# Seven deformable layers: where the hat weights are computed, which queues carry the first offsets, and how often semaphores are cleared

**Profiler page.** One profiled execution on the slowest core, in us unless ns is written; L12 is line 12 of the kernel. 1 busy time (PEld: TensorE's weight loads), 2 busy tenths in 40 slices (PEclk: granted clock), 3 DMA queues, 4 the chain that ended last, 5 costly groups with the idle time before them and its releaser, 6 DMA issues. The chain is left out here.

```text
span 4408.1 us, 87610 instructions
## 1 busy us (share of the span) xinstructions
PE 3289.6 (75%) x37253; PEld 2391.6 (54%) x37253; DVE 2627.3 (60%) x3451; ACT 2171.5 (49%) x3130; POOL 252.6 (6%) x457
## 2 busy tenths in 40 slices
PE   1188884402578987898789878987898789878986
PEld 0055553001235776567666756675667566756675
DVE  5989895575975554456455545554555455545554
ACT  1145454001004666566556655665566556655665
POOL 0000000001011100110011001100110011001100
PEclk7588886756789999999899989998999899989998
DMA  4000001052003311321132114211321132113211
GB/s 118 0 2 2 2 2 41 11 123 60 0 12 94 75 46 31 86 64 46 38 98 65 48 32 100 65 49 36 77 73 46 31 77 73 46 31 96 72 46 39
DMA packets 154671, 226.45 MB, mean 51 GB/s; under 512 B 124268, under 2 KB 128752, under 8 KB 137808
## 3 DMA queue, kind: packets, MB, share of 16 engines
q1 hardware_dynamic: 140816, 185.09, 16.6%
q0 software_dynamic: 13440, 35.40, 3.5%
HBM read 158.12 MB, written 24.83 MB: 42 GB/s over the span
## 5 line engine op out<-in xcount | busy, mean ns | idle before, releaser
L493 PE MATMUL a_lg_ps<-a_rmat,a_strings 96*128 96x512 f32 x256 | 166.4, 799 | 63.8 <-ACT a_strings L425 45.1
L450 ACT COPY a_pt<-a_turn_ps 128x512 f32<-128x512 f32 x128 | 69.2, 587 | 188.2 <-PE a_turn_ps L504 188.2
L1659 DVE TENSOR_TENSOR e3s_wta<-e3s_hats 128x640 f32<-128x640 f32 x204 | 153.9, 820 | 8.4 <-PE e3s_turn_ps L1460 8.4
L1659 DVE TENSOR_TENSOR e5s_wta<-e5s_hats 128x640 f32<-128x640 f32 x204 | 153.7, 821 | 8.3 <-PE e5s_turn_ps L1460 8.3
L1659 DVE TENSOR_TENSOR e6s_wta<-e6s_hats 128x640 f32<-128x640 f32 x204 | 153.8, 820 | 8.0 <-PE e6s_turn_ps L1460 8.0
L1564 ACT COPY e6s_wsel<-e6s_turn_ps 120x1024 f32<-120x1024 f32 x136 | 136.3, 1021 | 44.2 <-PE e6s_turn_ps L1460 44.1
L1659 DVE TENSOR_TENSOR e4s_wta<-e4s_hats 128x640 f32<-128x640 f32 x204 | 154.0, 821 | 6.2 <-PE e4s_turn_ps L1460 6.2
L1564 ACT COPY e3s_wsel<-e3s_turn_ps 120x1024 f32<-120x1024 f32 x136 | 136.0, 1020 | 43.7 <-PE e3s_turn_ps L1460 43.6
L1564 ACT COPY e2s_wsel<-e2s_turn_ps 120x1024 f32<-120x1024 f32 x136 | 136.2, 1021 | 43.3 <-PE e2s_turn_ps L1460 43.3
L1564 ACT COPY e1s_wsel<-e1s_turn_ps 120x1024 f32<-120x1024 f32 x136 | 135.9, 1020 | 43.8 <-PE e1s_turn_ps L1460 43.7
L1564 ACT COPY e4s_wsel<-e4s_turn_ps 120x1024 f32<-120x1024 f32 x136 | 136.1, 1021 | 43.3 <-PE e4s_turn_ps L1460 43.0
(11 more groups left out here) (650 smaller groups left out, 7978.4 us busy)
## 6 DMA issues: line engine op xcount, KB each, us to landing
b_wb<-pixel_weights_scratch SPq DMA_DIRECT2D x36, 512.0 KB, 19.8
e0s_win<-windows_scratch SPq DMA_DIRECT2D x51, 320.0 KB
e4s_win<-windows_scratch SPq DMA_DIRECT2D x51, 320.0 KB
e1s_win<-windows_scratch SPq DMA_DIRECT2D x51, 320.0 KB
e2s_win<-windows_scratch SPq DMA_DIRECT2D x51, 320.0 KB
e5s_win<-windows_scratch SPq DMA_DIRECT2D x51, 320.0 KB
e6s_win<-windows_scratch SPq DMA_DIRECT2D x51, 320.0 KB
e3s_win<-windows_scratch SPq DMA_DIRECT2D x51, 320.0 KB
```

The lines of the kernel that those rows point to most:

```text
L450: act.copy(pt[:, 4 * k:4 * k + 4, :], turn_ps[:, k % 2, :].rearrange("p (m n) -> p m n", n=P)).then_inc(turned_copied, 1)
L493: pe.matmul(lg_ps[:, e % 2, :], strings[0:96, e * P:(e + 1) * P], rmat[0:96, e * CH:(e + 1) * CH], start=True, stop=True).then_inc(lg_read ...
L1659: step = dve.tensor_tensor(view(to, a * 40, [[WIN, m], [Q, WR], [1, Q]]), view(hat, 0, [[HATS, m], [1, WR], [0, Q]]), view(hat, WR + Q * a ...
```

**Starting point.**

| what | us |
|---|---|
| median of 3 runs (4402.01 to 4411.08) | 4410.71 |
| profiled execution, its time / its span | 4410.28 / 4408.1 |
| PE busy (share of the span) | 3289.6 (75%) |
| DVE busy | 2627.3 (60%) |
| ACT busy | 2171.5 (49%) |
| mean granted TensorE clock | 0.874 |
| DVE waits for ACT's hats, layer 4 (16 waits) | 129.6 |
| PE `select` waits for ACT's weight copies, layer 4 (36 waits) | 29.8 |

**Computes.**

```python
def _layer(x, ow, ob, dw, g, b):
    offset = _conv2d(x, ow, ob)             # 18 channels: dy, dx of 9 taps
    y = _deform_conv2d(x, offset, dw)       # bilinear samples at the shifted places, then 9 taps x 32x32
    mean = y.mean(axis=(0, 2, 3))
    var = y.var(axis=(0, 2, 3))
    yn = (y - mean[None, :, None, None]) * lax.rsqrt(var + EPS)[None, :, None, None]
    return jax.nn.relu(g[None, :, None, None] * yn + b[None, :, None, None])
...
sampled = corner(y0i, x0i, (1 - ly) * (1 - lx)) + corner(y0i, x0i + 1, (1 - ly) * lx) \
        + corner(y0i + 1, x0i, ly * (1 - lx)) + corner(y0i + 1, x0i + 1, ly * lx)
```

**Patch.** The hats leave ScalarE: VectorE makes them right after `shift`, as min(-d, d) by one scalar_tensor_tensor and then max(0, 1 + that) by one tensor_scalar. Of the first part of the offsets, SyncE stores two images and GpSimd the other two, and the eleven loads are split into five on SyncE and six on GpSimd; the waits follow. The inner stages of a layer (the sampling, the two general ones and the normalisation) hand their semaphores to the layer, which clears them once at its end.

In the diff, the same edit of `Stage(...)` in `general_sample`, `general_places` and `sample_and_product` is left out.

```diff
...
-    def __init__(self, nc, ctx, tag):
-        self.nc, self.ctx, self.tag, self.sems = nc, ctx, tag, []
-        ctx.callback(self.end)
+    def __init__(self, nc, ctx, tag, home=None):
+        self.nc, self.ctx, self.tag = nc, ctx, tag
+        if home is None:
+            self.sems = []
+            ctx.callback(self.end)
+        else:
+            self.sems = home.sems
 
...
     with ExitStack() as ctx:
-        st = Stage(nc, ctx, outer.tag + "s")
+        st = Stage(nc, ctx, outer.tag + "s", outer)
         win = st.sb("win", [P, 2, TILES_X, P])
...
         turned, w_kept, selected, s_kept, y_made, y_kept = (st.sem(n) for n in ("turned", "w_kept", "selected", "s_kept", "y_made", "y_kept"))
+        stored_there, loaded_there = st.sem("stored_there"), st.sem("loaded_there")
         spread, stacked = st.sem("spread"), st.sem("stacked")
         flag_ready, flagged, flag_read = st.sem("flag_ready"), st.sem("flagged"), st.sem("flag_read")
-        link, alink = Link(st.sem("link")), Link(st.sem("alink"))
+        link = Link(st.sem("link"))
 
...
                     sp.wait_ge(conv_kept, 2 * (i1 // 2))
-                    for n in range(B):
+                    for n in range(B if k else B // 2):
                         sp.dma_start(offsets[n, :, :, :, (1 + i0) * TILES_X:(1 + i1) * TILES_X].rearrange("a t r f -> (a t) r f"),
...
                     s0, s1 = sweeps(k)
-                    sp.wait_ge(off_stored[k], 16 * B)
+                    if k == 0:
+                        sp.wait_ge(stored_there, 16 * (B // 2))
+                    sp.wait_ge(off_stored[k], 16 * (B if k else B // 2))
                     cols = (s1 - s0) * TILES_X
...
                     sp.dma_start(offa[0:3 * PER_TILE, :, s0 * TILES_X:s1 * TILES_X], source).then_inc(off_loaded[k], 16)
-                    for tap in range(3, TAPS_A):
+                    for tap in range(3, TAPS_A if k else 5):
                         ky = tap // 3
...
                 pool.memset(offb[:, :, :, :], 0.0).then_inc(cleared, 1)
+                i0, i1 = PARTS[0]
+                part, ni = region(0)
+                pool.wait_ge(conv_kept, 2 * (i1 // 2))
+                for n in range(B // 2, B):
+                    pool.dma_start(offsets[n, :, :, :, (1 + i0) * TILES_X:(1 + i1) * TILES_X].rearrange("a t r f -> (a t) r f"),
+                                   part[n * C:n * C + OFFS, :].rearrange("p (r f) -> p r f", r=PER_TILE)).then_inc(stored_there, 16)
+                pool.wait_ge(off_stored[0], 16 * (B // 2))
+                pool.wait_ge(stored_there, 16 * (B // 2))
+                for tap in range(5, TAPS_A):
+                    ky = tap // 3
+                    for p0, m, rho, shift in ((tap * PER_TILE, ky * Q, (Q - ky) * Q, 1), (tap * PER_TILE + ky * Q, (Q - ky) * Q, 0, 0)):
+                        at = offsets[0, 0, tap, rho:rho + m, :]
+                        source = bass.AP(at.tensor, at.offset + (1 + i0 - shift) * TILES_X,
+                                         [[(TILES_Y + 1) * TILES_X, m], [TAPS * PER_TILE * (TILES_Y + 1) * TILES_X, 2 * B], [1, (i1 - i0) * TILES_X]])
+                        pool.dma_start(offa[p0:p0 + m, :, i0 * TILES_X:i1 * TILES_X], source).then_inc(loaded_there, 16)
                 run = (ROWS + 1) * (W + 2) + W
...
 
-                def make_hats(i):
-                    act.wait_ge(shifted, 4 * (i + 1))
-                    h = hats[:, i % 2, :, :, :].rearrange("p j n f -> p (j n f)")
-                    alink(act, act.activation(h, h, ACT.Abs))
-                    act.activation(h, h, ACT.Relu, scale=-1.0, bias=one[:, 0:1]).then_inc(hatted, 1)
-
                 def keep_weights(k):
...
                     k = part_of[m]
-                    act.wait_ge(off_stored[k], 16 * B)
+                    if k == 0:
+                        act.wait_ge(stored_there, 16 * (B // 2))
+                    act.wait_ge(off_stored[k], 16 * (B if k else B // 2))
                     act.wait_ge(spread, 2 * (k + 1))
...
                     keep_conv(c)
-                make_hats(0)
                 if fresh:
...
                         keep_rows(h // 2 - 2)
-                    if u == 0 and h % 2 == 1 and h // 2 + 1 < TILES_Y:
-                        make_hats(h // 2 + 1)
                     if h in (1, 3, 7, 9, 11) and u == 4:
...
                     s0, s1 = sweeps(k)
-                    dve.wait_ge(off_loaded[k], 16 * 11)
+                    if k == 0:
+                        dve.wait_ge(loaded_there, 16 * 6)
+                    dve.wait_ge(off_loaded[k], 16 * (11 if k else 5))
                     for side, op in enumerate((ALU.max, ALU.min)):
...
                     k = part_of[min(i, len(part_of) - 1)]
-                    dve.wait_ge(off_loaded[k], 16 * 11)
+                    if k == 0:
+                        dve.wait_ge(loaded_there, 16 * 6)
+                    dve.wait_ge(off_loaded[k], 16 * (11 if k else 5))
                     if i >= 2:
...
 
+                def make_hats(i):
+                    dve.wait_ge(shifted, 4 * (i + 1))
+                    h = hats[:, i % 2, :, :, :].rearrange("p j n f -> p (j n f)")
+                    link(dve, dve.scalar_tensor_tensor(h, h, -1.0, h, ALU.mult, ALU.min))
+                    dve.tensor_scalar(h, h, 1.0, 0.0, ALU.add, ALU.max).then_inc(hatted, 1)
+
                 def row_stats(c):
...
                 shift(0)
+                make_hats(0)
                 for i in range(TILES_Y):
...
                         shift(i + 1)
+                        make_hats(i + 1)
                     if i in (0, 2, 6):
...
     with ExitStack() as ctx:
-        st = Stage(nc, ctx, outer.tag + "h")
+        st = Stage(nc, ctx, outer.tag + "h", outer)
         mv, mo = st.sb("mv", [P, 2]), st.sb("mo", [P, 4])
```

More of the change, by code:

```diff
@@ L1718, in general_sample @@
     with ExitStack() as ctx:
-        st = Stage(nc, ctx, outer.tag + "f")
+        st = Stage(nc, ctx, outer.tag + "f", outer)
         wts = st.sb("wts", [P, CKS, B * TAPS * 4])
@@ L1731, in general_places @@
     with ExitStack() as ctx:
-        st = Stage(nc, ctx, outer.tag + "o")
+        st = Stage(nc, ctx, outer.tag + "o", outer)
         pos, fl, tmp = (st.sb(n, [P, CKS, B * OFFS]) for n in ("pos", "fl", "tmp"))
@@ L1846, in sample_and_product @@
     with ExitStack() as ctx:
-        st = Stage(nc, ctx, outer.tag + "g")
+        st = Stage(nc, ctx, outer.tag + "g", outer)
         now = [st.sb(f"now{k}", [P, B * TAPS], U32) for k in range(2)]
```

**Outcome.** Change in run time: -5.6%.

| what | before | after |
|---|---|---|
| median, us | 4410.9 (4402.01 to 4411.09, 4 runs) | 4161.93 (4158.94 to 4167.88, 4 runs) |
| ratio, 95% interval | | 0.9442 [0.9425, 0.9459] |
| span of the profiled execution, us | 4408.1 | 4157.1 |
| DVE busy, us | 2627.3 | 2969.0 |
| ACT busy, us | 2171.5 | 1835.4 |

The account below looks back on a forecast made before the run. It took TensorE to set the pace, with stalls that ScalarE causes. Savings of 166 us (stalls), 39 (heads), 14 (ends) and 10 (clock, product waits) sum to about 229 us: 4182 us forecast, range 4140 to 4235.

Parts of the forecast that it names:

- The term of the stalls: Steps of a layer: 1.82 us of TensorE idle before a select goes, in 13 of 16 steps, seven layers: 166 us.
- That VectorE has room: In a step: VectorE idles 9.43 us waiting for hats, so two added passes, together 3.5 us, fit and stay hidden.
- the price taken for both passes: VectorE's two added passes over 1584 elements in a step: at most about 1.75 us each, together 3.5 us.
- The term of the clock: TensorE loses its clock less often; 10 us for this and a small wait on products.
- The term of the heads: Layer's head: the 5.54 us wait for first hats goes, in seven layers 39 us; the split brings little more.
- The mechanism of the hats: Layer's head: VectorE has the offsets earlier and can make the first hats while TensorE still convolves.
- The term of the ends: Layer's end: of 5.25 us before the normalisation, with three clears and barriers, 2 us saved, 14 us in all.
- The strongest way to the other side: Every step: VectorE's 3.5 us delay products, costing 1.7 us in 112 steps, 190 us; about 4550 us; slower given 0.04.

Follow-up runs that it names:

- e4s_sel_ps: Not a run: the buffer that TensorE's select matmuls of layer 4 write (line 1500).
- e4s_wsel: Not a run: the weight buffer that ScalarE's copies fill (line 1580) and TensorE's selects of layer 4 read.
- e4s_win: Not a run: the other buffer that TensorE's select matmuls of layer 4 read (line 1500).

**Why the total came out right while two of its terms did not.**

**The cause.** The hats stood in ScalarE's fixed order between its copies of weights out of PSUM, and TensorE waited for those copies. With the hats moved to VectorE and nothing else changed, the kernel took 4134.3 us, against 4413.8 for the kernel before on the same chip: 279 us, more than the 249 of the whole change. With the whole change and idle passes of 3.5 us at the old place in ScalarE's order, it took 4457.3 us, in one run. So what counts is not that VectorE gets its hats earlier, but that ScalarE has nothing else to do there.

**The term of the stalls was right.** The prediction took 1.82 us of idle time before a select, 13 times in each of seven layers, 166 us. TensorE's idle time between the first and last transposes of the layers fell from 266.2 to 100.0 us, by 166.2, and the trace of layer 4 before has 13 selects that stall for 1.7 or 1.8 us. For layer 4 the trace's group of selects shows what is left: 6.3 us of idle time that ScalarE's copies end, where the waits before summed to 29.8.

```profile
L1500 PE MATMUL e4s_sel_ps<-e4s_wsel,e4s_win 120*32 120x144 f32 x2176 | 95.3, 293 | 11.9 <-ACT e4s_wsel L1580 6.3 <-issue 5.6
```

**That VectorE has room was right, and the price taken for both passes was an upper bound.** The prediction bounded the two passes by 1.75 us each from a scalar_tensor_tensor over 4096 elements. They took 1.81 and 0.98 us. The first is a little over its bound, and the sum of 2.8 us is under the 3.5 taken. The Trainium skill, VectorE: DVE Perf Modes, section "Mode 2×_2P — use both read ports for one tensor", says that `tensor_scalar` can stream the two halves of its one tensor through both read ports, for two results a cycle, and that this needs that no second tensor takes the other port. The scalar_tensor_tensor has two tensor operands, and the trace agrees: 985 against 1808 ns over the same 1584 elements. The delay stays hidden, as weights are made two buffers ahead: in a plain step VectorE still waits for TensorE, 1.52 us at the place where it had waited 9.43 us for the hats. In the first step of layer 4, with nothing ahead, TensorE does wait for products, 1.7 us in the whole change and 3.6 us with all offset loads back on SyncE; in the later steps such waits stay at 0.4 us or less.

**The term of the clock was far too small.** The prediction gave 10 us to the clock and a small wait on products. TensorE's busy time for the same instructions fell by 66.9 us. The rows that show why were in the trace of before: in a step with a convolution, layer 0 stalls 1.82 us before a select and the convolution behind it takes 4.48 us, where the same one elsewhere takes 2.78.

```profile
1452.71 0.70 PE L1478 MATMUL e0s_sel_ps<-e0s_wsel,e0s_win 120*32 120x144 f32 x16 [1.82 <-ACT e0s_wsel L1564]
...
1453.92 4.48 PE L1418 MATMUL e0s_y_ps<-e0s_stack,d_tall 96*32 96x512 f32 x24
```

The granted clock was 1.00 up to that convolution, the stall included, and 0.62 on the mean of the 4.5 us from its start, part of them at 1.2 instead of 2.4 GHz (windows: us, busy of the engines, granted clock in the third column from the end):

```profile
1449.00:1453.90 4.90, 3.08 (x47) 2.07 (x44) 2.41 (x5) 4.87 (x7) 0.00 (x0) 1.00 0.00 0
1453.90:1458.40 4.50, 4.50 (x33) 1.34 (x36) 4.50 (x8) 0.77 (x2) 0.00 (x0) 0.62 0.01 4
```

By the clock records of the two traces, TensorE's clock stood at 1.2 GHz for 205 us of the seven stretches before and for 82 us after. Half of the difference, 61 us, is an estimate of what the lower clock had cost, most of the 66.9. A stall thus costs its own length and, where the clock falls to 1.2 GHz behind it, the slower work too.

**The term of the heads fell.** The prediction gave the heads 39 us, as VectorE would make the first hats while TensorE still convolves, and said that the split of the offset loads brings little. The heads gave 3.3 us, and in layer 4 TensorE's wait for the first products grew from 5.54 to 7.03 us. The mechanism of the hats was right: with the hats moved and the offsets left to SyncE the heads gave 41.1 us. The step that failed is the split, which was taken to bring little more because TensorE's convolutions would end last; with it the offsets come so late that TensorE waits again. On one queue, the window loads (six of 320 KB) are issued behind the offset loads, and the offsets are used 1.4 us after the last issue. With six loads on GpSimd, SyncE is done with its share of layer 4 at 1741.7 us and starts the windows while GpSimd still issues; VectorE then starts on the offsets 9.5 us after the last issue. With all stores and loads of these offsets back on SyncE and the rest of the change kept, the kernel took 4127.2 us and the heads were 34.4 us shorter than in the whole change. Held back until the offsets have landed, the window loads let the 8 KB loads of GpSimd land in 2.0 instead of 5.8 us (median of four), and the kernel took 4134.8 instead of 4161.9 us. The Trainium skill, DMA: Bandwidth & Descriptors, section "Issuing engines are not separate DMA queues", says that DMAs started by the scalar, sync or gpsimd engine run on the same 16 DMA engines and interleave; the trace agrees, with these two landing times. In the four layers that write new windows the split also brought the offsets later (layer 1: first used 28.8 us after the layer's start, against 25.3 before); what delays them there was not tried by itself, and stays open.

**The term of the ends was near.** The prediction gave 14 us to merged clears. From the last transpose to the normalisation 12.0 us were saved over seven layers, and 2.3 lost behind it, where the layer's one clear now stands: 9.7.

**The strongest way to the other side did not come.** It had VectorE's added passes delay products in every step, for a slower kernel of about 4550 us; in the whole change, waits of TensorE for products of more than 0.4 us stand only in the first step of each layer.

So 229 us were forecast and 249 measured (251 between the two traces), since the clock gave 57 us more than was allowed for it and the heads 36 less; the rest is 4 us less at the ends, and some 5 us ahead of the first layer, which the change does not touch. The term of the stalls, two thirds of the gain, came as forecast; that the total came so near is in part luck, as the two large misses have opposite signs.

**What to carry to other kernels.**

An engine at half load can still set the pace, if work that could be done elsewhere stands in its order between two items that the busiest engine waits for; move it to an engine whose idle time the same waits show, and count in the slow clock that can follow a stall, not only the stall. A single queue also orders traffic: before a few small urgent loads are split over two queues, look at what the first queue will issue as soon as it is done with its share. Test the parts of such a change one by one: here the hats and the merged clears without the split took 4127.2 us, and the whole took 4161.9.

**What was not expected of the hardware.**

Small loads of 8 KB on GpSimd's queue took 2.0 us with the window loads of SyncE held back and 5.8 us (median of four) beside them (1.9 MB), while all eleven loads, ahead of the windows on SyncE's queue, were in use 1.4 us after the last was issued. And stalls of the same length had different aftermaths: in the kernel before, the clock stayed at 1.00 behind the 1.82 us stall of a plain step (it ends at 2025.50 us), was 0.63 on the mean of the 4.6 us behind the same stall one step later (it ends at 2046.98 us), and 0.62 at the convolution behind the one in layer 0. With ScalarE's idle passes, behind 2.28 us, it was 0.68 in some steps and stayed at 1.00 in others.
